# GRU kernel: c's state product ahead of r's under one signal, z's sigmoid behind the tanh

### What is the reference?

```python
xp = jnp.einsum('bth,hk->btk', x, kernel) + b_i      # x = emb_table[input_ids]
def step(h, xt):
    rec = h @ rec_kernel + b_r
    xz, xr, xh = jnp.split(xt, 3, axis=-1)
    rz, rr, rh = jnp.split(rec, 3, axis=-1)
    z = jax.nn.sigmoid(xz + rz)
    r = jax.nn.sigmoid(xr + rr)
    hh = jnp.tanh(xh + r * rh)
    h_new = z * h + (1.0 - z) * hh
    return (h_new, h_new)
...
logits = last @ emb_table.T                          # 2048 x 12501
```

### Which lines change?

In a block that is not split, TensorE now does c's state product before r's, and only r's carries a signal, which stands for both; z's product carries none. ScalarE does r's sigmoid, the tanh behind the candidate rows' signal, and then z's sigmoid; the vocabulary's high part follows these. GpSimd's second and third gather wait for the joint signal of the following block, the fourth for nothing more. Split blocks keep their order; the counts waited for are adjusted (`rec`, `alone`).

```diff
+        b.joint = not b.split
+        b.rec = (blocks[g - 1].rec if g > 0 else 0) + (1 if b.joint else 2)
+        b.alone = (blocks[g - 1].alone if g > 0 else 0) + (not b.joint)
...
-                        elif i == 1:
-                            pool.wait_ge(s_rec, 2 * b.freed + 3)
-                        elif i == 2:
-                            pool.wait_ge(s_rec, 2 * b.freed + 4)
-                        else:
-                            pool.wait_ge(s_z_in, b.freed + 2)
+                        elif i < 3:
+                            pool.wait_ge(s_rec, blocks[b.freed + 1].rec if i == 2 else blocks[b.freed].rec + 1)
+                        elif not blocks[b.freed + 1].joint:
+                            pool.wait_ge(s_z_in, blocks[b.freed + 1].alone)
...
                 if not b.split:
+                    add_state(c_bank, h, 2, True)
                     add_state(r_bank, h, 1, False).then_inc(s_rec, 1)
-                    add_state(c_bank, h, 2, True).then_inc(s_rec, 1)
                     add_rows(z_bank, b, 0, True)
-                    add_state(z_bank, h, 0, False).then_inc(s_z_in, 1)
+                    add_state(z_bank, h, 0, False)
...
-                act.wait_ge(s_rec, 2 * g + 1)
+                act.wait_ge(s_rec, b.rec if b.joint else b.rec - 1)
                 nc.scalar.activation(r, r_bank, ACT.Sigmoid, bias=zr_bias[:, 1:2]).then_inc(s_r, 1)
-                act.wait_ge(s_z_in, g + 1)
-                nc.scalar.activation(z_bank, z_bank, ACT.Sigmoid, bias=zr_bias[:, 0:1]).then_inc(s_z, 1)
-                if b.vocab >= 0:
-                    high_part(b.vocab)
+                if not b.joint:
+                    act.wait_ge(s_z_in, b.alone)
+                    nc.scalar.activation(z_bank, z_bank, ACT.Sigmoid, bias=zr_bias[:, 0:1]).then_inc(s_z, 1)
                 if b.early:
                     for w in b.front:
                         copy_unit(w // UPP, w % UPP, x_ps[:, w % UPP])
                 act.wait_ge(s_turned, g + 1)
                 nc.scalar.activation(new, c_bank, ACT.Tanh, bias=bias_sb[:, 0, 2:3]).then_inc(s_cand, 1)
+                if b.joint:
+                    nc.scalar.activation(z_bank, z_bank, ACT.Sigmoid, bias=zr_bias[:, 0:1]).then_inc(s_z, 1)
+                if b.vocab >= 0:
+                    high_part(b.vocab)
...
-                dve.wait_ge(s_rec, 2 * g + 2)
+                dve.wait_ge(s_rec, b.rec)
                 dve.wait_ge(s_r, g + 1)
```

More of the change, by code:

```diff
@@ L42 @@
     early: bool = False
+    joint: bool = False
+    rec: int = 0
+    alone: int = 0
 @dataclass
```

### Where does the old version spend its time?

How to read it: one execution, slowest core, us unless ns; L and a number is a source line. 1 busy time by engine, 2 the same in 40 slices (tenths; PEclk the granted TensorE clock), 3 DMA queues, 4 the chain that set the end, 5 groups by cost and what they waited for, 6 DMA issues and landing times.

```text
span 1363.2 us, 17546 instructions
## 1 busy us (share of the span) xinstructions
PE 1137.7 (83%) x6031; PEld 823.2 (60%) x6031; DVE 797.2 (58%) x1481; ACT 682.2 (50%) x1203; POOL 764.8 (56%) x812
## 2 busy tenths in 40 slices
PE   7957777777877777778788888898999988999998
PEld 6944444444434434344466777777777767888875
DVE  6624445445545545445556766666666666777654
ACT  3523333333333333333346666656666657888744
POOL 0046666666666666666656666666666666666000
PEclk9978888888889988898989999999998999999999
DMA  8974555545555545554567777787777778999598
GB/s 258 383 245 141 147 148 145 146 145 154 143 152 147 153 143 151 147 148 145 141 196 240 255 252 254 248 252 247 252 240 252 242 244 258 301 304 303 213 367 332
DMA packets 127495, 294.29 MB, mean 216 GB/s; under 512 B 18096, under 2 KB 33456, under 8 KB 127408
## 3 DMA queue, kind: packets, MB, share of 16 engines
q0 software_dynamic: 51200, 157.34, 39.9%
q1 hardware_dynamic: 76208, 135.84, 28.4%
HBM read 171.30 MB, written 121.81 MB: 215 GB/s over the span
## 4 chain that ended last, share of the span: by engine, by line
PE 51%; another core or an unknown queue 13%; issue 11%; ACT 10%; DVE 10%; DMA 4%; POOL 0%; SPq 0%; DVEq 0%; ACTq 0%
PE c_ps L440 5%; PE r_ps L448 5%; PE c_ps L448 5%; PE x_ps L475 4%; DVE c_ps L723 4%; PE x_ps L473 4%; ACT logits L582 4%; PE x_ps L474 3%; PE z_ps L448 3%; PE r_ps L440 3%; ACT table_rows L590 3%; DMA out_dram<-logits 3%; DVE c_ps L732 2%; ACT table_rows L599 2%
## 5 line engine op out<-in xcount | busy, mean ns | idle before, releaser
L390 POOL DMA_INDIRECT gathered<-gate_table,index x800 | 762.9, 954 | 497.2 <-issue 204.2
L592 ACT ACTIVATE z_ps<-z_ps,zr_bias 128x512 f32<-128x512 f32 (+1 forms) x250 | 144.8, 579 | 263.7 <-remote 151.5
L440 PE MATMUL c_ps<-ident,gathered 128*128 128x128 f32 x800 | 117.8, 263 | 188.6 <-DVE c_ps L723 144.9
L440 PEld LDWEIGHTS c_ps<-ident,gathered 128*128 128x128 f32 x800 | 90.8, 144 | 285.0 <-DVE c_ps L723 202.8
L723 DVE SCALAR_TENSOR_TENSOR c_ps<-c_ps,bias_sb,table_rows 128x512 f32<-128x512 f32 (+1 forms) x250 | 162.4, 650 | 164.4 <-ACT table_rows L590 78.7
L590 ACT ACTIVATE table_rows<-r_ps,zr_bias 128x512 f32<-128x512 f32 (+1 forms) x250 | 151.3, 605 | 175.0 <-remote 82.4
L582 ACT ACTIVATE logits<-x_ps,nan_row 128x512 f32<-128x512 f32 (+1 forms) x325 | 210.1, 677 | 55.9 <-PE x_ps L475 26.8
L728 DVE TENSOR_TENSOR table_rows<-z_ps,state 128x512 f32<-128x512 f32 (+1 forms) x250 | 145.0, 580 | 154.0 <-ACT z_ps L592 89.4
L732 DVE SCALAR_TENSOR_TENSOR c_ps<-z_ps,table_rows 128x512 f32<-128x512 f32 (+1 forms) x250 | 147.8, 591 | 145.0 <-ACT table_rows L599 100.5
L599 ACT ACTIVATE table_rows<-c_ps,bias_sb 128x512 f32<-128x512 f32 (+1 forms) x250 | 150.5, 602 | 114.5 <-PE c_ps L440 73.2
L735 DVE TENSOR_TENSOR state<-table_rows,c_ps 128x512 f32<-128x512 f32 (+1 forms) x250 | 145.3, 581 | 26.1
(11 more groups left out here) (97 smaller groups left out, 1598.6 us busy)
## 6 DMA issues: line engine op xcount, KB each, us to landing
out_dram<-logits SPq DMA_DIRECT2D x192, 512.0 KB
gate_table<-table_rows SPq DMA_DIRECT2D x24, 768.0 KB, 5.0
gathered<-gate_table,index POOLq DMA_INDIRECT x800
emb_rows<-in_L_rec_emb_table_dram SPq DMA_DIRECT2D x48, 256.0 KB, 5.4
out_dram<-logits SPq DMA_DIRECT2D x8, 213.0 KB
logits<-in_r_input_ids_dram SPq DMA_DIRECT2D x1, 400.0 KB, 4.8
logits<-in_r_input_mask_dram SPq DMA_DIRECT2D x1, 400.0 KB, 5.7
gate_table<-table_rows SPq DMA_DIRECT2D x2, 192.0 KB, 9.5
```

The costliest lines, as they stand in the source:

```text
L390: nc.gpsimd.indirect_dma_start(tile_rows(slot, n).bitcast(F32), None, table, bass.IndirectOffsetOnAxis(ap=index[:, tile, b.t:b.t + 1], axi ...
L440: turned = nc.tensor.matmul(bank[:, n * P:(n + 1) * P].bitcast(F32R), tile_rows(slot, k)[:, gate * H:(gate + 1) * H], ident[:], is_transpo ...
```

### How fast was the old version?

| what | value |
|---|---|
| time, median of 3 runs | 1365.03 us (1362.85 to 1365.25) |
| the profiled execution's own time | 1365.05 us |
| its span in the trace | 1363.2 us |
| TensorE matmul busy | 1137.7 us, 83% of the span |
| VectorE busy | 797.2 us, 58% |
| GpSimd busy | 764.8 us, 56% |
| ScalarE busy | 682.2 us, 50% |
| mean granted TensorE clock, from 350 to 550 us | 0.91 of full speed |
| DMA busy share, from 350 to 550 us | 0.52 |

### What was predicted before the run?

Bound by a loop of hand-overs: a serial back half of 4.79 us, 5.5 us with hand-overs, 5.65 us with vocabulary, then late signals, gave 5.9 to 6.0 us a block, some 17 us more: 1382 us, between 1335 and 1415.

### Faster or slower?

The kernel now needs 2.4% more time.

The changed kernel takes 1395.74 us (median of 10 runs, 1389.89 to 1401.90), the kernel before 1362.55 us beside it: a ratio of 1.0240, with a 95% interval of 1.0217 to 1.0263. It is slower by 33 us. The profiled execution took 1403.4 us; its span is 1401.6 us.

A forecast was written before the change was run, and what follows sets the result against it.

The forecast's parts named there:

- The chain: Back half of an f32 block, tanh through scaling and candidate rows in series: 4.79 us, 5.5 us with seven hand-overs.
- the late signals: Candidate rows' signals arriving late, formerly meeting slack, now push the whole loop; tanh's such waits were 0.2 us a block.
- The delay of r hides under this loop: c's passes, 1.22 us a block, go ahead of r's sigmoid; claimed to cost nothing under the serial back half.
- the vocabulary's share: A vocabulary split inside every fourth block, adding about 0.17 us to the loop: 5.65 us.
- The rival: Half the TensorE signals and a freed fourth gather let the loop settle near 5.4 us, about 1327 us; chance 0.36 for faster.
- its premise: TensorE's signals arrive late: z's sigmoid lost 79.8 us to remote releasers before the change.
- a loop of hand-overs: Bound of the f32 stage: r's matmul, its sigmoid, scaling, candidate rows, next block's r; 5.80 us a block, no engine full.
- GpSimd's 5.0 us a block as a floor: Gathers in f32 blocks: 4 x 0.95 us a block plus issue gaps, near 5.0 us, as the least time.

### Why the prediction had the right side and half of the size

The forecast was slower, 1382 us; measured were 1395.74 us, 33 us above the kernel before instead of 17. The range held it, but one step of the argument failed and two terms of its sum were mis-sized. The chain was taken some 0.85 us a block too long and the late signals some 1.1 us too small; that these two miss in opposite ways, and the sum came as near as it did, is luck.

**The main cause of the measured slowdown is that z's sigmoid lost its own signal and hangs on the candidate rows' signal, which comes late about once in four blocks.** With z's signal and its place ahead of the tanh put back (and the vocabulary's high part with it), the kernel took 1377.49 us beside 1366.86 us of the kernel before: 1.55 of the change's 2.40% were gone, 21 us. With the place alone put back, and z still behind the candidate rows' signal, it took 1396.33 us, so the order of the two functions alone is not the cause. When the signal is late, tanh, z's sigmoid, keep, combine, subtract and scaling run one after another while TensorE waits: 4.7 us from the signal to its next work in the changed kernel, 2.9 us with z's signal back, and 1.6 us behind a late signal of r in the kernel before. Of the 1.75 us by which z's signal shortened the way from the late tanh to the scaling, 0.6 us are the vocabulary's low part, which no longer fell into that block; so a part of the 21 us may be its own.

**"The delay of r hides under this loop" was the step that failed.** The forecast let r's sigmoid wait for c's passes at no cost, because the serial chain of tanh, z, keep and update would be longer. It hides in undisturbed blocks: their loop is 4.66 us with c or with r in front. It does not hide in the others. After a pause of 5.65 us TensorE runs on the lower clock level, c's passes take 2.04 us, and r's sigmoid waits for them. With r put ahead of c again, under two signals, and nothing else, that block fell from 6.44 to 5.64 us and the one with the late signal from 9.54 to 8.77 us; the kernel took 1384.95 us beside 1366.86 us. That gave back 16 us, a part of it perhaps by way of GpSimd's second gather, which then waits for r's signal alone. The two parts sum to 37 us where 33 were measured, 2.71 points against 2.40, within the intervals of the ratios.

**The serial chain was right in kind and too large in size.** Forecast were 5.5 us without and 5.65 us with the vocabulary's share; the trace shows 4.66 us in an undisturbed block, and with most gathers of the stage left out (3 x 4.66 + 5.27) / 4 = 4.8 us on average. The sum added whole durations and a hand-over behind each. In the trace the next instruction on the same engine starts before the one ahead has ended: z's sigmoid starts 0.58 us after a tanh of 0.69 us, the combine 0.60 us after a keeping product of 0.69 us.

**The late signals were far too small in the sum.** It had 0.2 us from the rows and 0.25 to 0.35 us in the total of 5.9 to 6.0 us a block; 6.18 us measured less the 4.8 us of the bare loop leave 1.4 us, in a late block and a slow block behind it. The 19.1 us that the tanh lost to remote releasers before were no measure of it: in the kernel before the lateness was booked at z, 79.8 us, and at r, 60.2 us, and the tanh stood behind them on the same engine. When z no longer waited, the tanh got it: 117.2 us.

**The rival, fewer signals and therefore a faster loop, fell, though its premise held.** From 150 to 690 us the waits of ScalarE's gates that a remote releaser ended fell from 60.2 us at r, 79.8 us at z and 19.1 us at the tanh, 159 us in all, to 6.1 us at r and 117.2 us at the tanh, 123 us. But each that is left now holds up the whole back half. The fourth gather, freed from z's signal, brought nothing: with this part alone the kernel before took 1367.11 us against 1367.34 us. The 1327 us given for this rival also lay below the stated range, although it had a chance of 0.36.

**What bounds the stage** was named as a loop of hand-overs, with GpSimd's 5.0 us a block as a floor. With the gathers of 96 blocks left out, the kernel before took 1179.24 us and the changed one 1271.88 us: the change lengthens the bare loop by 93 us, about 0.94 us a block. In the kernel before, TensorE was then busy for 149.4 of the 150 us from 150 to 300 us, so its bare loop is TensorE's own work and not hand-overs; only the changed kernel's is a chain of them. That only 33 us show is, as far as these runs tell, because both bare loops, about 3.9 and 4.8 us, lie below what the gathers allow: GpSimd's floor and the late signals, whose pauses hide part of a longer loop. How the hidden 60 us divide between these two was not measured apart.

How a round of four blocks closes can be read from the trace of the changed kernel, though no run tested it. The late tanh starts a chain that ends with the joint signal of the slow block behind it; GpSimd's second gather waits for that signal (3.10 us, until 384.68 us), with it starts a run of eleven gathers 1.25 us apart, GpSimd waits again, and then the next late signal comes, at 400.24 us. The two undisturbed blocks run beside these eleven gathers, which would be why a shorter loop there brought nothing, while a shorter way from the late signal to the slow block's r did.

### What carries over to other kernels?

A signal that is saved makes its reader hang on a later one: ask what happens in the block where that later signal is late, and count what then runs in series until the busiest engine has work again. An idle time that the profile books under one instruction moves to the next reader when the first no longer waits, so take the sum over all readers of an engine's signals, not the row of the one that will remain. A shorter undisturbed loop is worth nothing where the time is set by disturbed blocks: with z put ahead of the tanh the loop fell from 4.66 to 4.32 us and the kernel's time did not move beyond its interval.

### What did the hardware show that was not expected?

TensorE's signals can come late while gathers stream in. In undisturbed blocks r's record ends at 414.05 us and its sigmoid starts at 414.09 us; in a late block the candidate rows' record ends at 421.22 us and the tanh starts at 425.55 us. The records of later matmuls run on as if nothing had happened, so the lateness is seen only in their readers. It is the signals that are held, and not TensorE's work: ahead of the late tanh at 400.24 us the semaphore events of the trace have the signal of the vocabulary's turned rows at 400.16 us, that of the candidate rows at 400.22 us and the joint one of the next block at 400.31 us. Two state products of 1.09 and 1.02 us lie between the last two by the records, so they had been done before. In the f32 blocks 24 tanhs start over 2 us behind the end of their candidate rows' record, and in 22 of these cases the last two signals come within 0.3 us of each other. With the gathers left out no wait of ScalarE or VectorE in the stage ends with a remote releaser. What in the gathers does it was not tried: the starts of the records show no wait of TensorE for gathered rows, and the gathers were issued 4 us or more ahead of the rows' use. The Trainium skill, in "Perfetto Trace Analysis", section "Tensor Engine Instruction (MATMUL, LD_WEIGHTS)", says that a matmul's end in the profile is estimated, and that its semaphore goes out only when PSUM has acknowledged all bytes; the 0.04 us of the undisturbed block agrees with the estimate, and the 4.33 us of the late one shows how far the estimated end and the signal at its reader can lie apart.

TensorE's clock fell in such a pause: 1.00 granted up to 303 us, with no matmul recorded from 299.4 to 304.3 us, then 0.50, which is 1.2 GHz. In the block behind the pause of 5.65 us c's passes took 2.04 us, and 1.09 us again one block later. "TensorE: Matmul & The Clock Gate" of the Trainium skill, section "What's actually happening", calls the throttled state the default and says that activity releases it; this trace agrees, with the level back after one block of work. The block behind a pause takes 6.44 us instead of 4.66 us in the changed kernel.
